# A two-layer expert network around an attention layer: twelve of sixteen passes sorted by expert instead of eight, with split operands in the tiles

### What does this kernel compute?

```python
x = x + 0.5 * ffn(layernorm(x)); x = x + attn(layernorm(x)); x = x + 0.5 * ffn(layernorm(x))
# ffn, with 8 experts of 176 hidden units, the best 2 for each token:
topk_scores, topk_idx = top_k(x @ w_gate, 2)
gating = sum(one_hot(topk_idx) * softmax(topk_scores)[..., None], axis=-2)
hidden = silu(einsum('bsd,edm->ebsm', x, w_g)) * einsum('bsd,edm->ebsm', x, w_u)
y = einsum('bse,ebsd->bsd', gating, einsum('ebsm,emd->ebsd', hidden, w_d))
# attn: q, v = x @ Wq.T, x @ Wv.T; state = scan of v with a decay per head
# y = layernorm(q * state) * gamma + shift; return (y * silu(x @ Wg.T)) @ Wo.T
```

### What does the change do?

BATCHES goes from four batches to six (f = 0: groups 2 to 7; f = 1: groups 0 to 5), so four passes stay dense (44 blocks) and there are 138 tiles. A tile's gate and up products become three products of 352 columns on high and low parts of rows and weights, written to one bank; VectorE makes the low part of the rows (XS_LO). The dense down product swaps its operands: its output is token-major, so the copy and the transposes behind it go, and ADD_UNIT reads the bank itself. The first five blocks use whole fp32 operands. The hidden units of an expert are split 96 and 80 instead of 88 and 88, all places in WHEN are new, and GpSimd applies the gates of one pass instead of two.

```diff
-FIRST_BLOCKS = 3
+FIRST_BLOCKS = 5
-HALF_HIDDEN = 88
+HALVES = 6, 5
-BATCHES = ((0, (3, 4)), (0, (6, 7)), (1, (0, 1)), (1, (3, 4)))
-POOL_GATED = ((0, 0), (0, 1))
+BATCHES = ((0, (2, 3)), (0, (4, 5)), (0, (6, 7)), (1, (0, 1)), (1, (2, 3)), (1, (4, 5)))
+POOL_GATED = ((0, 0),)
...
-                if step[0] == "DOWN_COPY":
...
-                    nc.scalar.activation(half_down[:], out_ps[:], ACT.Copy).then_inc(out_read, 1)
...
-                    nc.scalar.activation(xst[:, n % 2, 0:here], up_ps[0][:, 0:here], ACT.Copy).then_inc(up_read[0], 1)
+                    nc.scalar.activation(xs_hi[:, n % 2, 0:here], up_ps[0][:, 0:here], ACT.Copy).then_inc(xs_hi_done, 1)
...
-                    nc.vector.tensor_tensor(x_group(g), prep_ps[:], x_group(g), ALU.add).then_inc(prep_read, 1)
+                    nc.vector.tensor_tensor(x_group(g), out_ps[:], x_group(g), ALU.add).then_inc(out_read, 1)
+                if step[0] == "XS_LO":
...
+                    nc.vector.tensor_tensor(xs_lo[:, n % 2, 0:here], up_ps[0][:, 0:here],
+                                            xs_hi[:, n % 2, 0:here].bitcast(F32), ALU.subtract).then_inc(up_read[0], 1)
...
+                    if n < FIRST_BLOCKS:
+                        whole = xt[XT_NO["XT", f, g] % 2]
...
+                        nc.tensor.matmul(gate_ps[i][:], weights[0][0][:, b, :], whole[:], start=True,
+                                         stop=True).then_inc(gate_written[i], 1)
...
+                        nc.tensor.matmul(up_ps[u][:], weights[2][0][:, b, :], whole[:], start=True,
+                                         stop=True).then_inc(up_written[u], 1)
...
-                    nc.tensor.matmul(out_ps[:], down_block[:, b, :], hidden[:, n % HIDDEN_RING, :], start=b == 0,
-                                     stop=b == BLOCKS - 1).then_inc(down_done, 1)
-                if step[0] == "T_DOWN":
...
-                    transposes(prep_ps, half_down).then_inc(prep_written, 1)
+                    for t in range(TILES):
+                        last = nc.tensor.matmul(out_ps[:, cols(t)], hidden[:, n % HIDDEN_RING, cols(t)],
+                                                down_block[:, b, :], start=b == t == 0, stop=b == BLOCKS - 1 and t == TILES - 1)
+                    last.then_inc(down_done, 1)
...
-                    these = bass.ds(expert[batch, t] * HIDDEN, HIDDEN)
-                    nc.tensor.matmul(gate_ps[i][:, 0:HIDDEN], xst[:, c, cols(t % CHUNK)], gate_raw[:, these],
-                                     start=True, stop=True)
-                    nc.tensor.matmul(gate_ps[i][:, HIDDEN:2 * HIDDEN], xst[:, c, cols(t % CHUNK)], up_raw[:, these],
-                                     start=True, stop=True).then_inc(gate_written[i], 1)
+                    these = bass.ds(expert[batch, t] * PER_EXPERT, PER_EXPERT)
+                    dst = gate_ps[i][:, 0:2 * HIDDEN].rearrange("p (k b q) -> p k b q", k=2, b=BLOCKS)
+                    nc.tensor.matmul(dst, xs_hi[:, c, here], both_hi[:, :, :, these], start=True, stop=False)
+                    nc.tensor.matmul(dst, xs_hi[:, c, here], both_lo[:, :, :, these], start=False, stop=False)
+                    nc.tensor.matmul(dst, xs_lo[:, c, here], both_hi[:, :, :, these], start=False,
+                                     stop=True).then_inc(gate_written[i], 1)
```

More of the change, by code:

```diff
@@ new lines @@
+        STATS=(37, 106, 135, 225, 158, 180, 245, 296, 1009, 1212, 1718, 1896, 2126, 2291, 2908, 3132, 547, 828,
+            1426, 1513, 1791, 1922, 2487, 2809, 798, 1091, 1591, 1758, 1972, 2180, 2781, 2991),
+        MOMENTS=(47, 116, 152, 239, 284, 290, 353, 315, 1026, 1223, 1738, 1916, 2137, 2302, 2919, 3142, 557, 852,
+            1440, 1528, 1809, 1933, 2520, 2820, 813, 1103, 1601, 1771, 1983, 2190, 2801, 3002),
+        POW=(55, 125, 164, 247, 395, 441, 418, 452, 1054, 1257, 1751, 1936, 2162, 2313, 2937, 3172, 566, 872, 1472,
+            1550, 1874, 1947, 2675, 2850, 836, 1116, 1612, 1787, 1991, 2199, 2814, 3024),
@@ new lines @@
+        BIAS=(67, 196, 178, 283, 407, 463, 430, 464, 1067, 1269, 1767, 1950, 2175, 2325, 2957, 3185, 578, 895, 1497,
+            1563, 1886, 1960, 2688, 2862, 850, 1129, 1625, 1808, 2009, 2214, 2835, 3046),
+        NORM=(71, 203, 182, 286, 410, 466, 745, 728, 1073, 1273, 1770, 1954, 2178, 2330, 2960, 3188, 582, 899, 1504,
+            1566, 1890, 1986, 2691, 2878, 855, 1140, 1628, 1816, 2012, 2221, 2838, 3054)),
+    unit=dict(
+        T=(89, 284, 210, 312, 530, 489, 789, 812, 1093, 1293, 1789, 1974, 2197, 2348, 2988, 3213),
+        XT=(100, 303, 220, 318, 537, 496, 795, 818, 1101, 1303, 1798, 1982, 2206, 2356, 2994, 3220),
+        ROUTER=(125, 411, 239, 326, 549, 611, 850, 825, 1134, 1316, 1809, 1990, 2218, 2364, 3002, 3231),
+        TOP=(143, 421, 253, 344, 569, 623, 860, 838, 1144, 1326, 1819, 2000, 2228, 2375, 3025, 3241),
+        IDS=(188, 438, 268, 359, 586, 638, 875, 896, 1155, 1338, 1830, 2013, 2239, 2386, 3048, 3256)),
@@ new lines @@
+    dense=dict(
+        HI=(118, 313, 3004, 3227),
+        LO=(197, 432, 3014, 3250),
+        EXP=(154, 478, 3060, 3252),
+        PROBS=(204, 513, 3072, 3265),
+        GATES=(216, 532, 3081, 3283),
+        T_GATES=(264, 587, 3094, 3297),
+        GATES_COPY=(271, 604, 3102, 3303),
+        ADD_UNIT=(525, 807, 3523, 3735)),
+    block=dict(
+        BLOCK=(107, 133, 174, 193, 222, 247, 270, 289, 342, 365, 388, 443, 466, 494, 516, 535, 557, 573, 591, 645,
+            668, 691, 3162, 3180, 3199, 3256, 3274, 3310, 3333, 3356, 3379, 3402, 3425, 3448, 3470, 3493, 3516,
+            3540, 3563, 3586, 3608, 3631, 3654, 3677),
+        SILU_B=(146, 152, 198, 225, 241, 263, 308, 324, 358, 381, 404, 459, 483, 510, 532, 551, 573, 599, 609, 661,
+            684, 707, 3178, 3205, 3215, 3272, 3290, 3326, 3349, 3372, 3395, 3418, 3441, 3464, 3486, 3509, 3532,
+            3556, 3579, 3602, 3624, 3647, 3670, 3693),
+        PRODUCT_B=(166, 172, 210, 233, 262, 277, 320, 338, 367, 388, 411, 483, 500, 519, 541, 563, 580, 632, 653,
+            673, 698, 717, 3186, 3212, 3227, 3292, 3298, 3333, 3356, 3379, 3405, 3425, 3451, 3471, 3502, 3516, 3539,
+            3564, 3586, 3609, 3632, 3654, 3677, 3700),
+        GATED=(278, 291, 304, 317, 330, 343, 356, 369, 382, 405, 428, 611, 617, 646, 661, 667, 680, 686, 692, 704,
+            711, 735, 3194, 3221, 3235, 3304, 3310, 3341, 3364, 3387, 3414, 3433, 3459, 3479, 3510, 3529, 3558,
+            3572, 3594, 3617, 3640, 3663, 3686, 3708),
+        DOWN_BLOCK=(303, 316, 334, 356, 379, 402, 419, 430, 457, 480, 508, 619, 636, 659, 682, 705, 722, 736, 753,
+            767, 780, 793, 3288, 3301, 3324, 3347, 3370, 3393, 3416, 3439, 3462, 3484, 3507, 3531, 3554, 3577, 3600,
+            3622, 3645, 3668, 3691, 3702, 3713, 3724)),
@@ new lines @@
+    group=dict(
+        T_A=(605, 922, 1524, 1651, 1910, 2037, 2710, 2906),
+        XT_A=(614, 931, 1534, 1661, 1918, 2046, 2719, 2913),
+        VALUE=(628, 956, 1540, 1683, 1925, 2055, 2731, 2920),
+        QUERY=(714, 1039, 1554, 1720, 1939, 2150, 2744, 2952),
+        SCAN=(723, 986, 1551, 1698, 1938, 2082, 2752, 2933),
+        Y=(758, 1049, 1565, 1744, 1954, 2161, 2765, 2964),
+        GATE_A=(744, 1102, 1572, 1711, 1952, 2098, 2766, 3019),
+        SILU_A=(762, 1113, 1586, 1722, 1976, 2108, 2776, 3030),
+        T_Y=(776, 1084, 1585, 1752, 1966, 2173, 2774, 2974),
+        T_Z=(885, 1166, 1660, 1835, 2033, 2244, 2861, 3076),
+        AFFINE=(892, 1172, 1669, 1846, 2039, 2251, 2868, 3086),
+        Z=(905, 1181, 1678, 1866, 2052, 2260, 2877, 3104),
+        OUTPUT=(938, 1192, 1692, 1876, 2064, 2272, 2887, 3113),
+        ADD_A=(1000, 1204, 1709, 1888, 2116, 2283, 2898, 3124),
+        STORE=(2959, 3052, 3167, 3290, 3453, 3560, 3531, 3743)),
@@ new lines @@
+    batch=dict(
+        PICKED=(373, 659, 911, 1364, 2023, 2396),
+        COUNTS=(439, 731, 918, 1384, 2029, 2414),
+        RANKS=(446, 741, 924, 1391, 2035, 2422),
+        SLOTS=(466, 764, 943, 1463, 2065, 2446),
+        TABLE=(490, 788, 972, 1484, 2106, 2500),
+        SORT_EXP=(462, 706, 1012, 1482, 2011, 2400),
+        SORT_PROBS=(507, 869, 1032, 1521, 2029, 2480)),
+    rows=dict(
+        SCATTER=(488, 514, 540, 576, 602, 628, 654, 680, 784, 810, 846, 882, 908, 934, 960, 986, 1028, 1064, 1090,
+            1127, 1153, 1179, 1205, 1231, 1498, 1524, 1560, 1586, 1623, 1884, 1910, 1957, 2084, 2110, 2136, 2173,
+            2209, 2235, 2261, 2287, 2467, 2493, 2519, 2545, 2571, 2597, 2623, 2649),
+        GATHER=(1267, 1293, 1318, 1344, 1369, 1395, 1421, 1446, 1649, 1674, 1700, 1726, 1761, 1797, 1823, 1848,
+            2323, 2349, 2374, 2416, 2442, 2686, 2711, 2737, 2762, 2788, 2824, 2860, 2885, 2911, 2947, 2972, 2998,
+            3034, 3070, 3096, 3121, 3147, 3183, 3208, 3312, 3337, 3363, 3388, 3414, 3440, 3465, 3491)),
@@ new lines @@
+    chunk=dict(
+        LOAD=(728, 762, 796, 830, 864, 898, 1034, 1068, 1102, 1190, 1231, 1265, 1299, 1358, 1420, 1503, 1605, 1639,
```

(135 more changed lines are left out.)

109 lines of the change are left out of this document (12 added, 97 removed), and 79 rows, old and new, of tables (BLOCK, DOWN_BLOCK, DOWN_TILE, GATED).

### What did one profiled run look like?

How to read it: one execution, slowest core, us unless ns; L and a number is a source line. 1 busy time by engine, 2 the same in 40 slices (tenths; PEclk the granted TensorE clock), 3 DMA queues, 4 the chain that set the end, 5 groups by cost and what they waited for, 6 DMA issues and landing times.

```text
span 427.0 us, 7358 instructions
## 1 busy us (share of the span) xinstructions
PE 409.6 (96%) x2238; PEld 321.4 (75%) x2238; DVE 297.6 (70%) x1121; ACT 227.5 (53%) x510; POOL 213.5 (50%) x217
## 2 busy tenths in 40 slices
PE   6499999999999999999999999999999999999996
PEld 5476767666789886677979898876699976666663
DVE  2889798888575568675765575687757566777753
ACT  6556734534467744256786667646377742332221
POOL 3649758835124647788720478887541107700000
PEclk9799999999999999999999999999999999999998
DMA  8990000001212122433233233222341111110100
GB/s 229 317 305 36 1 15 12 25 27 49 75 50 82 51 63 66 119 94 86 58 88 98 76 100 88 74 65 82 98 141 51 50 44 45 49 32 2 50 25 25
DMA packets 43788, 32.47 MB, mean 76 GB/s; under 512 B 3814, under 2 KB 39526, under 8 KB 43750
## 3 DMA queue, kind: packets, MB, share of 16 engines
q1 hardware_dynamic: 39366, 23.60, 18.8%
q0 software_dynamic: 4096, 8.40, 7.1%
q10 hardware_dynamic: 288, 0.00, 0.0%
HBM read 15.47 MB, written 16.52 MB: 75 GB/s over the span
## 4 chain that ended last, share of the span: by engine, by line
PE 81%; POOL 6%; DVE 5%; DMA 3%; issue 3%; ACT 2%; SPq 0%; POOLq 0%; ACTq 0%; DVEq 0%
PE out_ps L1002 15%; PE out_ps L1056 9%; PE gate_ps L1030 6%; PE gate_ps L1032 6%; PE up_ps L1043 4%; PE gate_ps L936 4%; PE gate_ps L937 4%; PE up_ps L938 4%; PE up_ps L936 4%; PE up_ps L937 4%; PE gate_ps L938 4%; POOL xs_dram L534 3%; PE prep_ps L962 3%; POOL rows L548 3%; PE prep_ps L941 3%
## 5 line engine op out<-in xcount | busy, mean ns | idle before, releaser
L621 ACT ACTIVATE silu<-gate_ps 128x512 f32<-128x512 f32 x88 | 52.2, 596 | 92.0 <-PE gate_ps L938 91.1
L1002 PE MATMUL out_ps<-hidden,down_raw 128*128 128x512 f32 x176 | 89.5, 596 | 1.0 <-DVE hidden L414 0.6
L877 DVE TENSOR_TENSOR hidden<-up_ps,silu 128x512 f32<-128x512 f32 x88 | 60.2, 687 | 31.2 <-PE up_ps L938 24.6
L548 POOL DMA_INDIRECT rows<-slots_out,slot_row x64 | 64.7, 1011 | 31.4 <-issue 17.4
L534 POOL DMA_INDIRECT xs_dram<-kept_xn,slot_row x64 | 65.0, 1015 | 23.6 <-issue 17.2
L508 POOL TENSOR_TENSOR rstd<-ve,minus_half 128x4 f32<-128x4 f32 x32 | 35.9, 1123 | 56.3 <-DVE ve L744 56.0
L936 PE MATMUL gate_ps<-xt_hi,gate_hi 128*128 128x512 f32 x88 | 60.0, 682 | 1.2 <-DVE xt_lo L784 1.2
L1056 PE MATMUL out_ps<-down_rows,tile_ht 88*128 x368 | 56.2, 277 | 1.3 <-ACT tile_ht L659 1.0
L1056 PEld LDWEIGHTS out_ps<-down_rows,tile_ht 88*128 88x128 f32 x368 | 49.6, 191 | 5.5 <-issue 5.0
L893 DVE TENSOR_TENSOR tile_h<-gate_ps,tile_silu 128x176 f32<-128x176 f32 x92 | 30.0, 337 | 30.6 <-ACT tile_silu L649 17.1
L414 DVE TENSOR_TENSOR hidden<-hidden,gates 128x512 f32<-128x512 f32 x66 | 45.3, 689 | 1.4
(11 more groups left out here) (126 smaller groups left out, 743.3 us busy)
## 6 DMA issues: line engine op xcount, KB each, us to landing
xs<-xs_dram SPq DMA_DIRECT2D x20, 256.0 KB, 2.9
slots_out<-tile_out SPq DMA_DIRECT2D x20, 256.0 KB, 2.3
xs_dram<-zeros SPq DMA_DIRECT2D x2, 2048.0 KB, 10.6
x<-in_L_attn_x_dram SPq DMA_DIRECT2D x8, 256.0 KB, 6.7
out_dram<-x SPq DMA_DIRECT2D x8, 256.0 KB, 2.3
xs_dram<-kept_xn,slot_row POOLq DMA_INDIRECT x64, 2.3
rows<-slots_out,slot_row POOLq DMA_INDIRECT x64, 2.6
xs<-xs_dram SPq DMA_DIRECT2D x4, 192.0 KB
```

The lines of the kernel that those rows point to most:

```text
L548: nc.gpsimd.indirect_dma_start(out=rows[:, n % ROWS_RING, k, :], out_offset=None, in_=out_dram[batch][:, :], in_offset=bass.IndirectOffset ...
L621: nc.scalar.activation(silu[:, u, :], gate_ps[i][:], ACT.Silu).then_inc(gate_read[i], 1)
L877: nc.vector.tensor_tensor(hidden[:, n % HIDDEN_RING, :], up_ps[u][:], silu[:, u, :], ALU.mult).then_inc(up_read[u], 1)
L1002: nc.tensor.matmul(out_ps[:], down_block[:, b, :], hidden[:, n % HIDDEN_RING, :], start=b == 0, stop=b == BLOCKS - 1).then_inc(down_done, 1)
```

### How long did it take before?

| what | value |
| --- | --- |
| median of three runs (lowest, highest) | 430.4 us (429.95, 432.43) |
| the profiled execution: its own time, its span | 428.71 us, 427.0 us |
| busy: TensorE, VectorE, ScalarE, GpSimd | 409.6 us (96%), 297.6 us (70%), 227.5 us (53%), 213.5 us (50%) |
| chain that ended last: TensorE, GpSimd, VectorE, DMA | 81%, 6%, 5%, 3% of the span |
| 64 scatter and 64 gather transfers issued by GpSimd | 1.015 us and 1.011 us each |
| product of a block on VectorE (128x512) | 0.687 us each, 88 of them |
| granted TensorE clock, mean | 0.989 |

### What was predicted before the run?

TensorE, busy 96% of the span, bounds the kernel by issue time: 430.4 - 100 (blocks) - 3.5 (transposes) + 50 (tiles) + 3 (dearer products) + 1 (counts) - 3 (start) = 378 us; 2 us of waits added, 380 us, range 368 to 393.

### Did it help?

The kernel now needs 11.4% less time.

The kernel after takes 381.48 us (median, 380.14 to 381.64) against 430.5 us for the kernel before on the same chip: ratio 0.8858, 95% interval 0.8818 to 0.8897, a gain of 49 us. The forecast was 380 us. These are lines of the page of the kernel after: busy time by engine, the granted clock in 40 slices, the chain that ended last, and the costliest groups (line, engine, operation, count; busy us, mean ns; idle time before and its releaser).

The account below looks back on a forecast made before the run.

Parts of the forecast that it names:

- The main cause: On TensorE, 44 dense blocks leave at 2.27 us each (100 us) and 46 sorted tiles come (92 to 138), +50 us.
- Blocks and transposes: On TensorE, 44 blocks removed save 100 us; eight 0.44 us transpose groups (gates and down copies) save 3.5 us.
- dearer products: Token-major down products cost 0.04 us more per block, five whole-fp32 blocks 0.3 us more each: +3 us together.
- Tiles: Sorted tiles on TensorE: 138 at 1.28 us replace 92 at 1.38 us, +50 us.
- The saving of 0.10 us per tile through split products: Gate and up as three split products of 352 columns take about 0.50 us instead of 0.60 per tile.
- The start: First blocks no longer need the split, so TensorE's early wait of 5.14 us gives back some 3 us.
- the wait behind the weight splits: At the start TensorE stood 5.14 us for ScalarE's copy queued behind weight splits; some 3 us come back.
- dearer whole products: The five first blocks, on whole fp32 operands, cost TensorE 0.3 us more each.
- GpSimd, at about 255 us, does not pass TensorE: GpSimd rises to about 255 us with 64 more indirect transfers at 1.01 us each, staying below TensorE.
- The feared rival: Six batches chain scatter, load, store, gather and attention; TensorE waits about 10 us per batch: 438 us; slower given 0.03.
- waits in the middle: With no dense blocks left in the middle to fill TensorE's waits, 2 us are added.

### Why was the prediction right?

The forecast was 380 us (368 to 393) for a sum of TensorE's issue time; the kernel took 381.5 us, ratio 0.8858. Below, a sum of starts is the sum of the distances from one TensorE start to the next in a trace, listed idle time left out.

**The main cause was named.** 44 blocks leave and 46 tiles come, and TensorE, 96% busy before and after, does the tiles in less time. With only the sorting and its order changed (the tiles' products, the down products and the first blocks as before; the halves of 96 and 80 and the gating of one pass by GpSimd as after) the kernel took 395.9 us, ratio 0.9206 (0.9166 to 0.9246): 34 of the 49 us. In that run TensorE held 85% of the chain that ended last, its dense blocks cost 104.5 us instead of 205.2 us and its tiles 195.8 us instead of 130.1 us.

**That the sum came within 2 us is partly luck.** In the two traces the span fell by 47.1 us (the medians by 49 us), where the terms of the forecast make 50.5 us. Its tiles were 8.9 us too cheap by the tiles' own rows, and 5.9 us when the 3.0 us that their split products save in other work are counted with them. Blocks and transposes came out 3.2 us better than forecast, and the start and the waits 0.7 us worse, so about half of the error in the tiles was made up elsewhere.

**Blocks and transposes.** The forecast took off 100 us of blocks and put 3 us back for dearer products, 97 us net; the sums of starts show 99.1 us less. For transposes of gates and down copies it took off 3.5 us, eight groups of four. The traces show 4.6 us less, since twelve groups go: four of gates, and all eight of down copies, those of the four passes that stay dense too. Token-major down products by themselves were not run. The three smaller parts undone together cost 15.0 us, the tiles' products put back alone 9.6 us and the first blocks 5.8 us; what is left, 15.0 - 9.6 - 5.8 us, is nothing that these intervals can tell from zero.

**Tiles.** The forecast said +50 us, with 1.38 us for a tile before and 1.28 us after; the sums show +58.9 us, 1.41 us and 1.37 us for a tile. The saving of 0.10 us per tile through split products was mis-sized: at one place in the traces a tile with the transposes behind it does take 0.94 us instead of 1.04 us, but with whole operands put back everything on TensorE took 9.5 us more, 0.07 us per tile, part of it in groups beside the tiles, and the kernel 9.6 us (2.6 either way), not 13.8 us.

**The start.** The forecast gave 3 us back for the wait behind the weight splits and took 1.5 us for the dearer whole products, 1.5 us net. With the first blocks split again the kernel took 385.8 us, so the part is worth 5.8 us (2.0 either way); in the two traces the first tile starts 3.6 us later. Two things were larger or left out. Idle time in the first 40 us fell from 9.7 us before to 4.0 us after, and is 10.3 us with the first blocks split again. And the forecast had no term for the clock. Before, TensorE stood from 10 to 15 us and then had a granted clock of 0.51 and 0.81 in the next two stretches of 5 us; after, the clock is 1.00 in all of them. With the first blocks split again TensorE issues split products 0.43 us apart instead of 0.235, from 22.6 to about 27.4 us; from these figures I estimate some 2 us lost to the clock. The Trainium skill (TensorE: Matmul & The Clock Gate, section What's actually happening) gives an idle array 1.2 GHz, half of the full 2.4 GHz; the traces agree, with split products 0.43 us apart behind the wait and 0.235 us elsewhere.

**What was wrong and did not show.** The forecast said that GpSimd, at about 255 us, does not pass TensorE. The busy time is right (256.8 us), though not by its parts: 213.5 us before, 64.6 us for 64 more transfers and some 14 us less for one pass of gates make 264 us. As a total GpSimd stays below TensorE even with the 53.4 us of issue, 0.30 us at nearly each of the 192 indirect transfers, that no busy figure holds: 310 against 367 us. What the forecast missed is that between the first transfer and the last GpSimd is taken up for 277 of 305 us, where it was 212 of 313 us before. With a third of the tiles' split products left out, 23 us of TensorE's work as reckoned and 14.3 us by the sums of starts, the kernel took 376.3 us, 4.6 us less (2.5 either way), and GpSimd held 39% of the chain against 20% for TensorE. I read this as two limits that lie close together in the kernel after; a new order of the steps for that run was not tried. The Trainium skill (DMA: Bandwidth & Descriptors, section SWDGE vs HWDGE vs iDMA) says that the descriptors of transfers issued from GpSimd are computed by software on it; the traces show that each transfer holds GpSimd for 0.97 us, not what it does in that time.

**The feared rival** was a chain of scatter, load, store, gather and attention in which TensorE waits 10 us per batch, 438 us. TensorE's idle time stayed at 13.1 us; behind the first 40 us it rose by 5.4 us, where the forecast had added 2 us for waits in the middle. The mechanism is real all the same: with one batch taken back and its dense passes left at the end the kernel took 440.0 us, TensorE being two thirds busy at a clock of 0.72 and 0.60 from 280 to 320 us; with the same passes moved into that stretch it took 417.3 us.

### What carries over to other kernels?

When one engine is full and hardly waits, price a change by that engine's distance from start to start, in the forms that the trace already holds; here that came within 2 us, with a tile term 6 us too low, half of which other terms made up. The saving of a form that the trace did not hold yet, the split products of 352 columns, was the term that missed most (9.5 instead of 13.8 us). But check the engine next in line with its issue time added to its busy time, over the stretch in which it works: GpSimd shows 68% of the span and was taken up for 91% of that stretch, and the next saving on TensorE, 23 us as reckoned, gave 4.6 us. An order of work tuned around fillers is part of the kernel: taking one batch out cost 36 us with its substitute in the empty stretch, and 24 us more with the substitute left at the end.

### What did the hardware show that I had not expected?

- Where split and whole products alternate, the records move the border between them: the first split product behind an fp32 group starts 0.25 us ahead of the second instead of 0.17, and the four transposes ahead of a split product take 0.35 us instead of 0.44. Judged alone, the tile seemed to have saved nothing (0.59 against 0.60 us); with its neighbour it saved 0.10 us at that place, and 0.07 us on the mean of 138 tiles.
- An indirect transfer of 128 rows costs GpSimd 1.27 us from one to the next, of which the profile counts 0.97 as busy.
- A wait of 5 us near the start is paid twice: TensorE then shows a granted clock near half (0.51 before, 0.56 with the first blocks split again) and issues at 0.43 us what it issues at 0.235 us otherwise. In the kernel after a wait of 1.64 us (to 245.76 us) was also followed by such a stretch, with a granted clock of 0.91 from 240 to 260 us:

```profile
245.76 0.63 PE L963 MATMUL up_ps<-ident,xs 128*128 128x128 f32 x4 [1.64 <-DVE xs_lo L905]
...
247.42 0.64 PE L1066 MATMUL gate_ps<-both_hi,xs_hi 128*128 x1
247.86 0.49 PE L1067 MATMUL gate_ps<-both_lo,xs_hi 128*128 x1
248.15 0.49 PE L1068 MATMUL gate_ps<-both_hi,xs_lo 128*128 x1
```

The products of this tile start 0.44 and 0.29 us apart instead of 0.25 and 0.17.
